# A transformer layer on eight cores: a reordered prologue, and the normalised input turned by DMA instead of TensorE

### What does this kernel compute?

```python
xn = _layernorm(x)                       # x: [8, 8192, 1024] float32
x = x + attention(xn) + ffn(xn)

def attention(x):                        # 16 heads of 64, chunks of T=128
    q, k, v = proj(wq, bq), proj(wk, bk), proj(wv, bv)
    intra = softmax(q @ k.T / 8, within the chunk) @ v
    k_means, v_means = k.mean(over the chunk), v.mean(over the chunk)
    inter = softmax(causal over chunks, q @ k_means.T / 8) @ v_means
    return (intra + inter) @ wo.T + bo

def ffn(x):                              # 1024 -> 256 -> 4096 -> 256 -> 1024
    return gelu(x @ U1 @ V1 + b1) @ U2 @ V2 + b2
```

### Which lines change?

It has four parts. In the prologue SyncE loads the first tile of x ahead of all constants, the four bias tensors become one tensor with one transfer, GpSimd starts no weight but U1 until the third tile of x is there, and x of the second super-chunk is loaded ahead of the row biases and the first residual rows. VectorE's wait for the row biases, the statistics of the second super-chunk, its inverse deviation on ScalarE and `k_means(0)` are put later. From tile 8 on, `xn_turn` and `xnt_out` are gone: SyncE turns each normalised tile from `xn_tm` straight into `xn_fm` with one DMA transpose (`turn_xn`), issued ahead of two stores. VectorE's order in the feed-forward stage changes with it: the four `ln_apply` are put around `av_out`, and `k_means(i)` goes behind the output tiles.

```diff
-FFN_AT = {1: "out21", 6: "av", 9: "out30", 11: "out31", 13: "vm",
-          16: "xnt0", 20: "xnt1", 24: "xnt2", 28: "xnt3"}
+FFN_AT = {1: "out21", 6: "av", 9: "out30", 11: "out31", 13: "vm"}
...
+            def turn_xn(t):
+
+                st, sl = t % 4, t % 2
+                if st == 0:
+                    sp.wait_ge(*full_of(("p", t // 4 - 1, 1)))
+                    sp.wait_ge(*full_of(("v", t // 4 - 1, 7)))
+                sp.wait_ge(v_xn, t + 1)
+                sp.dma_start_transpose(
+                    out=xn_fm[:].rearrange("p (ec f) -> p ec f", ec=8)[:, :, st * 128:st * 128 + 128],
+                    in_=xn_tm[:, sl * 1024:(sl + 1) * 1024]).then_inc(d_xt[sl], 16)
...
+            load_x(0)
             sp.dma_start(out=ident_b[:], in_=identb_c.ap()).then_inc(d_cst, 16)
-            for t in range(4):
+            sp.dma_start(out=small[:], in_=small_h).then_inc(d_cst, 16)
+            sp.dma_start(out=sel[:], in_=sel_c.ap()).then_inc(d_cst, 16)
+            for t in range(1, 4):
                 load_x(t)
-            for dst, src in ((b1_f, b1_h), (bq_f, bq_h), (bk_f, bk_h), (bv_f, bv_h)):
-                sp.dma_start(out=dst[:], in_=src).then_inc(d_cst, 16)
-            sp.dma_start(out=sel[:], in_=sel_c.ap()).then_inc(d_cst, 16)
+            for t in range(4, 8):
+                load_x(t)
             sp.dma_start(out=bob2[:], in_=bo_h.partition_broadcast(128)).then_inc(d_bob, 16)
             sp.dma_start(out=b2_tmp, in_=b2_h.partition_broadcast(128)).then_inc(d_bob, 16)
             for u in range(3):
                 load_res(u)
-            for t in range(4, 8):
-                load_x(t)
             for i in range(nsc):
                 if i:
+                    if i + 1 < nsc:
+                        for t in range(4 * i + 4, 4 * i + 8):
+                            turn_xn(t)
                     store(4 * i - 2)
                     store(4 * i - 1)
...
             load(U1, u1_h, 0, 2048, d_u1)
+            gp.wait_ge(d_x[2], 16)
             for j in range(2):
                 load(V1, v1_h, 4096 * j, 4096 * j + 4096, d_v1[j])
...
-            gp.wait_ge(v_cst, 1)
             for i in range(nsc):
...
                     if more and s == 0:
-                        pe.wait_ge(*read_of(("xnt", 4 * (i + 1) + 3)))
+                        if i == 0:
+                            pe.wait_ge(*read_of(("xnt", 7)))
+                        else:
+                            for j in range(2):
+                                pe.wait_ge(d_xt[j], 32 * i)
                         qk(i + 1, 0)
...
-            pe.wait_ge(d_cst, 96)
+            pe.wait_ge(d_cst, 48)
...
             def ln_apply(t):
                 st, sl = t % 4, t % 2
                 ve.wait_ge(s_rstd, t // 4 + 1)
-                if t >= 2:
+                if t >= 10:
+                    ve.wait_ge(d_xt[sl], 16 * (t // 2 - 4))
+                elif t >= 2:
                     ve.wait_ge(*full_of(("xnt", t - 2)))
...
             for t in range(4):
                 ln_stats(t)
-            ve.wait_ge(d_cst, 96)
-            after_own(ve.tensor_scalar(bq_eff[:], bq_f[:], 0.125, None, ALU.mult))
-            ve.wait_ge(d_bob, 32)
-            after_own(ve.tensor_tensor(bob2[:], bob2[:], b2_tmp, ALU.add))
-            ve.memset(z1[:], 1.0).then_inc(v_cst, 1)
+            ve.wait_ge(d_cst, 48)
+            after_own(ve.tensor_scalar(bq_eff[:], bq_f, 0.125, None, ALU.mult))
             normed(0)
             for rc in range(2):
                 p_out(0, rc)
+            q_out(0)
...
             if nsc > 1:
                 for t in range(4, 8):
                     ln_stats(t)
-            q_out(0)
...
+            ve.wait_ge(d_bob, 32)
+            after_own(ve.tensor_tensor(bob2[:], bob2[:], b2_tmp, ALU.add))
             for s in range(8):
                 v_out(0, s)
-            k_means(0)
             if nsc > 1:
                 normed(4)
+            k_means(0)
             vm_add(0)
...
                     o_out(i - 1, 2, 1)
-                    k_means(i)
+                    if more:
+                        ln_apply(t)
+                        ln_apply(t + 1)
                     av_out(n)
+                    if more:
+                        ln_apply(t + 2)
+                        ln_apply(t + 3)
                     o_out(i - 1, 3, 0)
                     o_out(i - 1, 3, 1)
+                    k_means(i)
                     vm_add(i)
-                    if more:
-                        normed(t)
                     q_out(i)
...
             inverse_std(0)
-            ac.wait_ge(d_cst, 96)
+            ac.wait_ge(d_cst, 48)
             gelu(0)
+            for j in range(16):
+                qk_out(0, j)
             if nsc > 1:
                 inverse_std(1)
-            for j in range(16):
-                qk_out(0, j)
```

More of the change, by code:

```diff
@@ L61, in ffn @@
                 fill(("vm", i), AVB)
-            elif at and i + 1 < nsc:
-                fill(("xnt", 4 * (i + 1) + int(at[-1])), TB)
     def attention(i):
@@ L122, in build_nc @@
     wo_h = dram("L0_attn_wo", [128, 8192])
-    bq_h = dram("L0_attn_bq", [128, 8])
-    bk_h = dram("L0_attn_bk", [128, 8])
-    bv_h = dram("L0_attn_bv", [128, 8])
+    small_h = dram("biases", [128, 56])
     bo_h = dram("L0_attn_bo", [E])
@@ L128, in build_nc @@
     v1_h = dram("L0_ffn_V1", [128, 8192])
-    b1_h = dram("L0_ffn_b1", [128, 32])
     u2_h = dram("L0_ffn_U2", [128, 8192])
@@ L169, in build_nc @@
     sel = sb("sel", [128, 127], BF16)
-    bq_f = sb("bq_f", [128, 8], F32)
+    small = sb("small", [128, 56], F32)
+    bq_f, bk_f, bv_f, b1_f = small[:, 0:8], small[:, 8:16], small[:, 16:24], small[:, 24:56]
     bq_eff = sb("bq_eff", [128, 8], F32)
-    bk_f = sb("bk_f", [128, 8], F32)
-    bv_f = sb("bv_f", [128, 8], F32)
-    b1_f = sb("b1_f", [128, 32], F32)
     bns = sb("bns", [128, 24], F32)
@@ L189, in build_nc @@
     read = [sem(f"read{i}") for i in range(8)]
-    d_cst, d_bob = sem("d_cst"), sem("d_bob")
+    d_cst, d_bob, d_xt = sem("d_cst"), sem("d_bob"), [sem("d_xt0"), sem("d_xt1")]
     d_u1, d_v2, d_tr = sem("d_u1"), sem("d_v2"), sem("d_tr")
@@ L200, in build_nc @@
     d_out = [sem(f"d_out{j}") for j in range(RR)]
-    v_cst, v_bv, v_bob = sem("v_cst"), sem("v_bv"), sem("v_bob")
+    v_bv, v_bob = sem("v_bv"), sem("v_bob")
     v_stat, v_xn, v_km, v_max, v_rz, v_rz2, v_own = (
@@ L537, in ffn @@
                         value_means(i)
-                    elif at and i + 1 < nsc:
-                        xn_turn(4 * (i + 1) + int(at[-1]))
             def attention(i):
@@ L740, in _ @@
                 p_out(0, rc)
+            q_out(0)
+            ve.tensor_copy(H_rot[:, 0:1024].rearrange("p (a b) -> p a b", a=8),
+                           bv_f.unsqueeze(2).to_broadcast([128, 8, 128])).then_inc(v_bv, 1)
             if nsc > 1:
@@ L743, in _ @@
                     ln_stats(t)
-            q_out(0)
-            ve.tensor_copy(H_rot[:, 0:1024].rearrange("p (a b) -> p a b", a=8),
-                           bv_f[:].unsqueeze(2).to_broadcast([128, 8, 128])).then_inc(v_bv, 1)
+            ve.wait_ge(d_bob, 32)
+            after_own(ve.tensor_tensor(bob2[:], bob2[:], b2_tmp, ALU.add))
             for s in range(8):
                 v_out(0, s)
-            k_means(0)
             if nsc > 1:
                 normed(4)
+            k_means(0)
             vm_add(0)
@@ L892 @@
     shared = {
-        "L0_attn_wq": lhs(g("L0_attn_wq").T, 8, 8), "L0_attn_bq": cols(g("L0_attn_bq")),
-        "L0_attn_wk": lhs(g("L0_attn_wk").T, 8, 8), "L0_attn_bk": cols(g("L0_attn_bk")),
-        "L0_attn_wv": rhs(g("L0_attn_wv").T, 8), "L0_attn_bv": cols(g("L0_attn_bv")),
+        "L0_attn_wq": lhs(g("L0_attn_wq").T, 8, 8), "L0_attn_wk": lhs(g("L0_attn_wk").T, 8, 8),
+        "L0_attn_wv": rhs(g("L0_attn_wv").T, 8),
+        "biases": np.ascontiguousarray(np.concatenate(
+            [cols(g(k)) for k in ("L0_attn_bq", "L0_attn_bk", "L0_attn_bv", "L0_ffn_b1")], axis=1)),
         "L0_attn_wo": rhs(g("L0_attn_wo").T, 8),
@@ L898 @@
         "L0_ffn_U1": lhs(g("L0_ffn_U1"), 8, 2), "L0_ffn_V1": lhs(g("L0_ffn_V1"), 2, 32),
-        "L0_ffn_b1": cols(g("L0_ffn_b1")),
         "L0_ffn_U2": np.ascontiguousarray(
```

### What did one profiled run look like?

How to read it: one execution, slowest core, us unless ns; L and a number is a source line. 1 busy time by engine, 2 the same in 40 slices (tenths; PEclk the granted TensorE clock), 3 DMA queues, 4 the chain that set the end, 5 groups by cost and what they waited for, 6 DMA issues and landing times.

```text
span 1837.8 us, 34817 instructions; the slowest of 8 cores (1830.4 to 1837.8 us)
## 1 busy us (share of the span) xinstructions
PE 1680.8 (91%) x10896; PEld 785.7 (43%) x10896; DVE 933.0 (51%) x1740; ACT 958.3 (52%) x3009; POOL 475.7 (26%) x338
## 2 busy tenths in 40 slices
PE   0097999999999999999999999999999999999955
PEld 0043444444444444444444444444444444444422
DVE  1113544635464555646455564646465564646434
ACT  0061456555555556565555556565655656465552
POOL 1000322322223222313223232323322231323333
PEclk9998999999999999999999999999999999999978
DMA  9931233333334133423324233333413332322313
GB/s 172 183 93 46 42 110 84 101 92 85 112 73 135 36 100 98 104 90 72 128 57 128 54 98 98 90 101 75 133 36 108 92 101 90 67 86 56 107 35 92
DMA packets 231694, 168.02 MB, mean 91 GB/s; under 512 B 204896, under 2 KB 204896, under 8 KB 229984
## 3 DMA queue, kind: packets, MB, share of 16 engines
q1 hardware_dynamic: 229504, 152.17, 31.3%
q0 software_dynamic: 2016, 13.63, 4.5%
HBM read 95.51 MB, written 33.55 MB: 70 GB/s over the span
## 4 chain that ended last, share of the span: by engine, by line
PE 78%; DMA 6%; ACT 5%; issue 3%; another core or an unknown queue 3%; DVE 3%; POOL 2%; SPq 0%; DVEq 0%; ACTq 0%; POOLq 0%
PE B L381 19%; PE B L510 12%; PE B L480 12%; PE B L522 12%; PE B L393 9%; DMA AT<-Ex 4%; ACT Ex L819 4%; PE B L484 3%; PE B L455 2%; PE B L462 2%; PE B L369 2%; PE B L423 2%; PE B L360 2%; DMA x_ring<-L_attn_hidden_states 1%
## 5 line engine op out<-in xcount | busy, mean ns | idle before, releaser
L819 ACT ACTIVATE Ex<-B,negm 128x128 bf16<-128x128 f32 x1024 | 363.5, 380 | 417.4 <-DVE negm L678 409.7
L326 POOL TENSOR_TENSOR Ex<-Ex,rz 128x1024 bf16<-128x1024 bf16 x128 | 242.6, 1896 | 1066.4 <-DVE rz L699 1066.4
L799 ACT ACTIVATE H_rot<-B,b_f 128x512 bf16<-128x512 f32 x512 | 347.6, 687 | 202.0 <-PE B L510 201.3
L510 PE MATMUL B<-P_fm,V 128*128 128x512 bf16 x1024 | 299.5, 379 | 1.1 <-DVE P_fm L644 1.1
L522 PE MATMUL B<-H_rot,U 128*128 128x512 bf16 x1024 | 296.7, 379 | 0.9 <-ACT H_rot L799 0.9
L480 PE MATMUL B<-wo,attn 128*128 128x512 bf16 x1024 | 247.4, 385 | 1.1 <-DVE attn L708 0.9
L393 PE MATMUL B<-wv,xn_fm 128*128 128x512 bf16 x1024 | 240.8, 379 | 0.0
L381 PE MATMUL B<-xn_fm,wq 128*128 128x512 bf16 x1024 | 234.8, 381 | 2.2 <-ACT q_fm L806 1.8
L381 PE MATMUL B<-xn_fm,wk 128*128 128x512 bf16 x1024 | 230.9, 379 | 0.0
L819 ACT ACTIVATION_READ_ACCUMULATOR Ex<-B,negm 128x1 f32 x1024 | 225.3, 220 | 0.0
L338 POOL TENSOR_TENSOR out_st<-out_st,bob 128x1024 f32<-128x1024 f32 x64 | 151.4, 2379 | 281.8 <-DMA out_st<-L_attn_hidden_states 278.1
(11 more groups left out here) (62 smaller groups left out, 1576.2 us busy)
## 6 DMA issues: line engine op xcount, KB each, us to landing
x_ring<-L_attn_hidden_states SPq DMA_DIRECT2D x64, 512.0 KB, 5.1
out_st<-L_attn_hidden_states SPq DMA_DIRECT2D x64, 512.0 KB, 4.0
out<-out_st SPq DMA_DIRECT2D x64, 512.0 KB, 3.2
V<-L_ffn_V POOLq DMA_DIRECT2D x2, 1024.0 KB, 24.7
U<-L_ffn_U POOLq DMA_DIRECT2D x2, 1024.0 KB, 31.5
wq<-L_attn_wq POOLq DMA_DIRECT2D x2, 1024.0 KB, 47.6
wk<-L_attn_wk POOLq DMA_DIRECT2D x2, 1024.0 KB, 60.8
wv<-L_attn_wv POOLq DMA_DIRECT2D x2, 1024.0 KB, 77.6
```

Source lines behind the costliest of these rows:

```text
L326: gp.tensor_tensor(e, e, rz1[:, 8 * (n % 2):8 * (n % 2) + 8].unsqueeze(2) .to_broadcast([128, 8, 128]), ALU.mult).then_inc(p_norm, 1)
L510: mm = pe.matmul(out[:], V1[:, (g * 2 + rc) * 128:(g * 2 + rc + 1) * 128], P_fm[:, rc * 512:(rc + 1) * 512], start=(rc == 0), stop=(rc == 1))
L799: ac.activation(H_rot[:, (g % 4) * 512:(g % 4) * 512 + 512], B[b][:], AF.Gelu_apprx_tanh, bias=b1_f[:, g:g + 1]).then_inc(read[b], 1)
L819: ex = ac.activation(Ex[n % 2][:, (4 * r + p) * 128:(4 * r + p + 1) * 128], B[S_EVEN + r][:, p * 128:(p + 1) * 128], AF.Exp, bias=negm[:, ...
```

### What were the times without the change?

| | |
|---|---|
| time, median of 3 runs | 1843.61 us (lowest 1840.37) |
| profiled execution: its time, its span | 1839.46 us, 1837.8 us |
| spans of the 8 cores | 1830.4 to 1837.8 us, granted clock 0.982 to 0.984 |
| busy: PE, ACT, DVE, POOL | 1680.8 (91%), 958.3 (52%), 933.0 (51%), 475.7 us (26%) |
| PE busy from 930 to 1035 us | 103.23 of 105.00 us, granted clock 1.00 |
| PE in the 40 slices of the span | 0 in the first slice, 0 in the second, 9 in nearly all others but the last two (5) |
| DMA traffic in the first two slices | 172 and 183 GB/s; 91 GB/s mean |

### Faster or slower?

Change in run time: -4.9%.

The changed kernel takes 1751.28 us (lowest 1750.18), the kernel before 1843.18 us in the same comparison: a ratio of 0.951, 95% interval 0.949 to 0.953. The prediction was 1753 us, faster.

The account below looks back on a forecast made before the run. TensorE was taken to idle until 83.25 us in the prologue and to limit the loop (busy 103.23 of 105.00 us). 1843.6 - 62 - 3 - 25 gave about 1753 us, 8 times in 10 between 1737 and 1788.

Parts of the forecast that it names:

- a list of three: Prologue: constants come with x's first tiles, row-bias wait behind the feed-forward, x shares only with U1; first transpose at 21-25 us.
- 84.6 us of TensorE work: Prologue, first transpose to end of values: TensorE time carried over from the old kernel, so values end near 108 us.
- the forecast 12 to 13: Between values and loop: about 12 to 13 us remain of 15.7, with the key means behind the transposes.
- The prediction's worst case: Feed-forward stages: DMA turns queue behind Ex's, holding TensorE's banks 13 us in each of 14, giving 1935 us; slower: 0.02.
- 62 us for the prologue: Before the loop: likeliest saving from TensorE's earlier start, within a range of 55 to 65 us.
- 3 for the step from the values to the loop: Between values and loop: 3 us subtracted in the sum, with key means moved behind the transposes.
- 25 for the loop: Loop: 14 super-chunks lose four transposed tiles each, at 0.45 us of TensorE, saving 25 us.

### Why was the prediction right?

**The main cause.** The time fell by 92 us, the spans of the two profiled executions by 87.8. Of these, 61.2 were won before the end of the first feed-forward stage (it ended at 65.01 instead of 126.24 us), because TensorE starts at 21.16 instead of 83.25 us. It can, because the weights are held back until the third tile of x has landed: with that one wait added to the old kernel and nothing else, TensorE started at 22.74 us and the kernel took 1791.7 instead of 1840.4 us. The rest, some 27 us, is TensorE time in the loop, which no longer transposes: with as many transposes that nobody uses put back into the changed kernel, it took 1782.5 instead of 1751.3 us.

**The start of TensorE.** The prediction put the fourth tile of x at 16 to 20 us and the first transpose at 21 to 25; they were 16.2 and 21.16. It gave the reason as a list of three: constants sent earlier, the wait for the row biases moved, x sharing with no weight but U1. Only the third carries that start by itself. With all else of the change and the weights started at once, x was complete at 45.7 us, the first transpose at 50.43 us and the time 1775.5 us; so the new order without the hold brings 33 of the 62 us, and the hold without the new order 60.5. In the changed kernel with the row-bias wait and its two transfers put back in front, the first transpose came only 1.3 us later, and two executions took 1748 and 1749 us. With the row-bias wait moved and nothing else, the old kernel gained 13.5 us.

The waits that the old kernel's chain showed, 32 us for constants and 18 for row biases, were real, but they were one cause in two places. In the old kernel each of SyncE's transfers from the second tile of x on landed 0.2 us behind a weight transfer (most of them 1 MB), one behind each. The four biases landed at 34.6, 41.7, 49.0 and 55.8 us (issue plus time to landing). So a transfer of 4 to 32 KB took a turn of 6 to 7 us, and a row bias of 512 KB one of 9 to 10 us.

The Trainium skill, "DMA: Bandwidth & Descriptors", section "Issuing engines are not separate DMA queues", says that transfers of all engines run on the same 16 DMA engines and interleave. The trace agrees: SyncE's transfers and the weights from GpSimd landed in turn, and a bias of 4 KB landed 43.6 us after its issue beside the weights and 10.4 us after it with the weights held. The same page, "Rules for kernel authors", would merge small transfers, as the change does with its biases; with the weights held, the four unmerged ones cost nothing that can be seen, for TensorE started at 22.74 us with them. Beside running weights each of them took a turn of its own, so there merging should save some 20 us (an estimate from those turns; no run has it alone).

**What the reordering is for.** The hold alone left 9.5 us to the full new prologue with the old loop (1791.7 against 1782.2 us; 5.3 us between the spans of the profiled executions). Its trace shows two things that the reordering changes. The second super-chunk's x came in at 73.9 us, and ScalarE's work on it stood ahead of the projection copies, so that TensorE stood still for 4.2 us in the middle of q. And the key means stood ahead of the transposes, so that 16 us passed between the values and the loop's first projection, against 10 to 11 with the new order. The first gain is spent again, since the new order waits for wv instead; the second stays. No run has these parts one by one, so what each is worth is not shown.

**From the first transpose to the values.** The prediction carried over 84.6 us of TensorE work and said the weights would allow it only just. They did not quite: TensorE waited 4.0 us for the second half of wv, and worked the rest of the values at a mean granted clock of 0.88 (13.95 us for 56 matmuls; 12.26 for as many in the run with the row-bias wait put back, where the wait had been 1.4 us). The values ended at 112.4, not near 108 us: 55.4 us earlier than before, where some 60 were forecast. From there to the loop's first projection 10.2 us remained instead of the forecast 12 to 13. So the prologue gave 60.8 us up to that projection (183.43 to 122.64 us), within the 55 to 65 that the prediction allowed. The DMA engines are now full from 21 to 112 us (shares 0.98 to 1.02). Order still counts: the row biases and two residual rows pass ahead of the second half of wv, and with the row biases moved to the front the values ended at 109.1 us.

**The loop.** 14 super-chunks times four tiles times 0.45 us, 25 us, was forecast. A middle super-chunk went from 104.05 to 102.25 us, exactly four times 0.45. Behind the loop's first projection the span lost 27 us in all; the 2 us beyond the forecast are mostly two super-chunks in which the old kernel was slower than in their neighbours (105.44 us and 107.56 us), for a reason that no run shows.

**The way to a slower kernel.** The prediction's worst case, that VectorE would stand waiting for DMA turns and hold TensorE's banks, did not come about: a turn lands in 3.2 us, VectorE waited 7.2 us for them in the whole run, TensorE never. In the stage that was read the first turn is issued once VectorE has the first tile ready (914.74 us), and VectorE's next output tile waits for TensorE anyhow, 2.58 us after the last normalisation.

**The sum.** The prediction added up 62 us for the prologue, 3 for the step from the values to the loop and 25 for the loop: 1843.6 - 62 - 3 - 25, about 1753 us, against 1751.3. Its own landmarks give less: values that end near 108 instead of 167.8 us are 60 us, and with the 3 that is 63 and not 65, so 2 to 3 us are counted twice. Measured in the spans, the terms were 55.4, 5.4 and 27.0, which is 87.8 and not 90. That the total still fits within 2 us is in part luck: the median of the time fell by 91.9 us, 4 more than the spans of the two profiled executions.

### What carries over to other kernels?

When the first work waits for small inputs while weights stream, look at the landing times of everything on the small queue. If a few KB take nearly as long as half a MB, a new order of that queue saves one turn for each transfer that no longer stands ahead (33 of the 62 us by which TensorE starts earlier here), and holding the stream back until the first inputs are in saves nearly all of it at once (60.5 us of them, with one line). Then look for what the earlier start meets next, here the second super-chunk's x and the last weight, since both became waits only when TensorE began early. A transpose moved from a saturated TensorE to DMA is worth its time in TensorE's stream (0.45 us per tile here), not its time between waits (0.62 to 1.03 us). Here the DMA turns stayed hidden: VectorE, which feeds them, had idle time where they stood.

### What did the runs show of the hardware?

- A transfer's time to landing hung on what ran beside it and stood ahead of it, hardly on its size: 4 KB took 36.9 to 49.8 us beside the weights and 10.2 to 10.6 us with the weights held. Beside them, SyncE's transfers landed one for each weight transfer of 1 MB, 6 to 7 us apart for 4 to 32 KB and 9 to 10 for 512 KB of row bias; the biases merged to 28 KB took 7.2 us with the weights held and 13.4 us with them running.
- Eight 128x128 transposes took 0.45 us in TensorE's full stream. Between waits in the changed kernel's prologue they took 0.62 us at a granted clock of 1.00 (at 114.05 us) and 1.03 us at 0.50 (at 117.79 us); one price does not serve for all. The very first groups took 1.02 to 1.03 us too, but the trace's records of the clock begin behind them, at 34 us (before: 94 us), so the 1.00 listed for those stretches is no reading.
- After a wait of 4.0 us in the middle of the projections the granted clock was 0.55 over the next 3.5 us, most of them at the lower of its two levels (1.2 of 2.4 GHz), and 0.98 over the 10.5 behind them; after a wait of 1.4 us, the same matmuls ran 12.3 us, at full clock.
- A DMA turn of 128x1024 bfloat16 landed in 3.2 us, one of 128x1536 in 3.7 us, with stores and loads beside it.
